# First batch of a graph attention layer: order and queues of the loads of weights, edges and bias

### Which function is being tuned?

```python
# x (8,1500,64), adj (8,1500,1500) of 0/1, H=4 heads, D=16
feats   = einsum('bnf,hfo->bhno', x, kernel)
f_self  = einsum('bnf,hfd->hbnd', x, attention_kernel)
f_other = einsum('bnf,hfd->hbdn', x, attention_kernel_2)
scores  = einsum('hbnd,hbdm->hbnm', f_self, f_other)
m       = leaky_relu(adj * scores, 0.2) / sqrt(16) + where(adj == 0, -1e9, 0)
attn    = softmax(m, axis=-1) * (adj != 0)          # per head, 1500 x 1500
y       = relu(einsum('bhnm,bhmo->bhno', attn, feats) + bias)
out     = layernorm(x + y, axis=-1)
```

### What does the change do?

The six weight transfers, all issued by ACT before, are divided: the half `k = 0` on ACT's queue, the half `k = 1` on SP's, behind x and ahead of the edges. SP then waits until all six have landed before it issues the first two blocks of edges, and waits for the three first parts of the projection (`first_part[0]`) before it issues the other two. The load of the bias moves from ACT to SP, behind the edges and ahead of the turns. ACT runs one small exponential ahead of its first copies, and VectorE waits for it at the end of its memsets; the memset of `ones` moves to the front. The stacks are read on ACT's queue before and after.

```diff
--- before.py
+++ after.py
@@ -195,6 +195,7 @@
         normed = sem("normed")
         pads = sem("pads")
         x_pads = sem("x_pads")
+        exp_ready = sem("exp_ready")
         mask_pads = sem("mask_pads")
         ident_ready = sem("ident_ready")
         vals_init = sem("vals_init")
@@ -231,6 +232,14 @@
                                          parts_dram[k, c0:c0 + HF, :].rearrange("(i r d) n -> r d i n", r=RG, d=D)[r]
                                          ).then_inc(stacks_in, 16)
 
+        def load_weights(engine, k):
+            rows = slice(k * F, (k + 1) * F)
+            for c, w in enumerate((w_self, w_other)):
+                engine.dma_start(w_proj[rows, k, c * HF:(c + 1) * HF].rearrange("f (h d) -> f h d", h=H),
+                                 w.rearrange("h f d -> f h d")).then_inc(weights_in, 16)
+            engine.dma_start(w_val[rows, k * HF:(k + 1) * HF].rearrange("f (h d) -> f h d", h=H),
+                             w_feat.rearrange("h f d -> f h d")).then_inc(weights_in, 16)
+
         def batches(batch):
             for b in range(B):
                 batch(b, b % 2, first=b == 0, last=b == B - 1)
@@ -269,8 +278,15 @@
             sp.sem_inc(stored[1], 32)
             sp.wait_ge(x_pads, XB)
             load_x(0, 0)
+            sp.wait_ge(w_zeros, 2)
+            load_weights(sp, 1)
+            sp.wait_ge(weights_in, 96)
             for j in range(SJ):
+                if j == 2:
+                    sp.wait_ge(first_part[0], NS)
                 load_edges(0, 0, j)
+            sp.dma_start(bias_rep[:, :],
+                         bias.rearrange("a b h d -> (a b) (h d)").broadcast_to([P, HF])).then_inc(bias_in, 16)
             for j in range(SJ):
                 sp.wait_ge(mask_made, j + 1)
                 turn(0, 0, j)
@@ -707,17 +723,9 @@
             act.sem_inc(numer_free, 1)
 
             act.wait_ge(w_zeros, 2)
-            for k in range(2):
-                rows = slice(k * F, (k + 1) * F)
-                act.dma_start(w_proj[rows, k, 0:HF].rearrange("f (h d) -> f h d", h=H),
-                              w_self.rearrange("h f d -> f h d")).then_inc(weights_in, 16)
-                act.dma_start(w_proj[rows, k, HF:2 * HF].rearrange("f (h d) -> f h d", h=H),
-                              w_other.rearrange("h f d -> f h d")).then_inc(weights_in, 16)
-            for k in range(2):
-                act.dma_start(w_val[k * F:(k + 1) * F, k * HF:(k + 1) * HF].rearrange("f (h d) -> f h d", h=H),
-                              w_feat.rearrange("h f d -> f h d")).then_inc(weights_in, 16)
-            act.dma_start(bias_rep[:, :],
-                          bias.rearrange("a b h d -> (a b) (h d)").broadcast_to([P, HF])).then_inc(bias_in, 16)
+            load_weights(act, 0)
+            act.wait_ge(pads, 1)
+            nc.scalar.activation(nwt[:, 0:1], ones[:, 0:1], ACT.Exp).then_inc(exp_ready, 1)
 
             def take_xT(src, r):
                 return nc.scalar.copy(xT[:, 3 * r:3 * r + 3, :], src[:, 0:3 * P].rearrange("f (j n) -> f j n", n=P))
@@ -808,6 +816,7 @@
         def _(dve):
             dve.sem_inc(big_read, 2)
             dve.sem_inc(pv_done, PROBS)
+            dve.memset(ones[:, :], 1.0).then_inc(pads, 1)
             for p in range(XB):
                 dve.memset(x_sb[p][64:P, NT - 1, :], 0.0).then_inc(x_pads, 1)
             for w in (w_proj[:, :, :], w_val[:, :]):
@@ -818,7 +827,7 @@
                 dve.memset(vals[p][:, :, :, D:D + 1], 1.0).then_inc(vals_init, 1)
             for m in (norm, row_max, row_tmp):
                 dve.memset(m[:, :], 0.0).then_inc(pads, 1)
-            dve.memset(ones[:, :], 1.0).then_inc(pads, 1)
+            dve.wait_ge(exp_ready, 1)
 
             def norms(buf, r, n, flags):
                 dve.wait_ge(misc_full, n)
```

### Where does the old version spend its time?

The page is one execution under the profiler, slowest core; times in us unless marked ns, Lnnn a source line. Parts: engine busy times, 40 slices in busy tenths (PEclk is TensorE's granted clock), DMA queues, the critical chain, the costliest instruction groups (busy, mean ns, idle before and its releaser), DMA issues.

```text
span 810.3 us, 18757 instructions
## 1 busy us (share of the span) xinstructions
PE 754.6 (93%) x7260; PEld 249.5 (31%) x7260; DVE 724.4 (89%) x1337; ACT 669.0 (83%) x1293; POOL 311.9 (38%) x423
## 2 busy tenths in 40 slices
PE   4199999999999999999999999999999999999991
PEld 3033233332333333332333323333333323323330
DVE  3298999899998999899998999989999899999991
ACT  2289888888888888898888889888888988898891
POOL 3024513344425236154333444352361543442134
PEclk9699999999999999999999999999999999999996
DMA  9898696358992698856984679726878569744000
GB/s 257 183 258 182 207 220 166 123 100 243 244 221 60 163 182 236 201 117 203 164 202 149 118 230 262 211 62 117 224 228 216 91 190 169 213 153 71 4 21 21
DMA packets 195726, 135.39 MB, mean 167 GB/s; under 512 B 177488, under 2 KB 177488, under 8 KB 195632
## 3 DMA queue, kind: packets, MB, share of 16 engines
q1 hardware_dynamic: 192800, 131.65, 66.0%
q10 hardware_dynamic: 2832, 2.49, 1.8%
HBM read 87.79 MB, written 9.36 MB: 120 GB/s over the span
## 4 chain that ended last, share of the span: by engine, by line
PE 74%; DVE 18%; issue 4%; ACT 1%; DMA 1%; POOL 1%; ACTq 1%; POOLq 0%; DVEq 0%
PE z L563 36%; PE numer L600 31%; DVE z L886 15%; PE misc L498 3%; PE misc L538 2%; PE misc L504 1%; DMA w_val<-in_L_gnn_kernel 1%; PE misc L491 1%; ACT probs L794 1%; PE z L498 1%; DVE norm L826 1%; DVE mean L900 0%; ACTq L714 0%; ACT proj L728 0%; POOLq L110 0%
## 5 line engine op out<-in xcount | busy, mean ns | idle before, releaser
L886 DVE SCALAR_TENSOR_TENSOR z<-z,maskT 128x512 f32<-128x512 f32 (+1 forms) x1152 | 694.0, 675 | 50.6 <-PE z L563 49.6
L794 ACT ACTIVATE probs<-z 128x512 f32<-128x512 f32 (+1 forms) x1152 | 622.0, 592 | 107.4 <-PE z L563 88.7
L563 PE MATMUL z<-self_st,other_st 64*128 64x512 f16 (+1 forms) x2304 | 403.5, 379 | 25.4 <-issue 17.4
L600 PE MATMUL numer<-probs,vals 128*32 128x256 f32 (+1 forms) x4608 | 356.7, 385 | 0.6
L563 PEld LDWEIGHTS z<-self_st,other_st 64*128 64x128 f16 x2304 | 112.7, 93 | 339.2 <-ACT probs L794 207.8
L372 POOL TENSOR_SCALAR mask<-edges 128x1500 int16<-128x1500 f32 x96 | 138.4, 1441 | 43.1 <-DMA edges<-in_adj 36.2
L600 PEld LDWEIGHTS numer<-probs,vals 128*32 128x32 f32 x4608 | 93.6, 108 | 155.6 <-ACT probs L794 86.8
L406 POOL TENSOR_TENSOR sums<-sums,rden 128x256 f32<-128x256 f32 x24 | 14.9, 620 | 284.1 <-DVE rden L897 284.1
L425 POOL TENSOR_SCALAR mean<-mean 128x4 f32<-128x4 f32 x24 | 5.4, 226 | 126.9 <-DVE mean L900 126.9
L397 POOL TENSOR_TENSOR part<-proj,part 128x512 f16<-128x512 f32 x21 | 23.8, 1160 | 0.0
L498 PE MATMUL misc<-xT,w_proj 128*128 128x512 f32 (+1 forms) x56 | 23.7, 525 | 0.0
(11 more groups left out here) (64 smaller groups left out, 197.2 us busy)
## 6 DMA issues: line engine op xcount, KB each, us to landing
edges<-in_adj SPq DMA_DIRECT2D x88, 750.0 KB, 6.3
parts_dram<-part SPq DMA_DIRECT2D x14, 384.0 KB, 4.4
self_st<-parts_dram SPq DMA_DIRECT2D x56, 96.0 KB, 3.3
other_st<-parts_dram SPq DMA_DIRECT2D x56, 96.0 KB, 4.1
edges<-in_adj SPq DMA_DIRECT2D x8, 468.8 KB
x_sb<-in_x SPq DMA_DIRECT2D x8, 352.0 KB
out<-cent SPq DMA_DIRECT2D x8, 352.0 KB
maskT<-mask SPq DMA_TRANSPOSE x96, 4.3
```

The costliest lines, as they stand in the source:

```text
L563: return nc.tensor.matmul(z[:, v % BUFS, 0:WIDTH[st]], other_st[par][rows, h // RG, c * P:(c + 1) * P], self_st[par][rows, h // RG, st * W ...
L600: m = nc.tensor.matmul(numer[h * OW:(h + 1) * OW, cols], vals[par][:, c, h, :], probs[:, g % PROBS, h, cols], start=c == 0 and half == 0, ...
L794: nc.scalar.activation(slot, bank, ACT.Exp, scale=LOW).then_inc(expd, 1)
L886: nc.vector.scalar_tensor_tensor(bank, bank, FLOOR, maskT[(par + st) % 2][:, c, 0:WIDTH[st]], ALU.max, ALU.mult).then_inc(masked, 1)
```

### How long did it take before?

| what | before |
|---|---|
| median of the runs | 812.71 us |
| the profiled execution | 812.01 us, its span 810.3 us |
| PE busy | 754.6 us (93%) |
| DVE busy | 724.4 us (89%) |
| ACT busy | 669.0 us (83%) |
| POOL busy | 311.9 us (38%) |
| granted clock of TensorE, mean | 0.981 |
| chain that ended last | PE 74%, DVE 18%, issue 4% |

### Faster or slower?

Run time went up by 0.56%.

| | before | after |
|---|---|---|
| median of 8 runs | 812.79 us (812.49 to 813.79) | 817.76 us (814.03 to 819.71) |
| ratio | | 1.0056, 95% interval 1.0039 to 1.0073 |
| the profiled execution | 812.01 us, span 810.3 us | 817.57 us, span 815.8 us |
| granted clock, mean | 0.981 | 0.973 |

What follows compares the result with a forecast made beforehand. The prediction sized only the start, up to the first scores at 36.85 us, where turns and stack reads share the DMA engines: first unit at 34.5 us, so 812.7 - 2.3 = 810.4 us, other terms nothing; range 807.0 to 815.0 us.

Steps and rivals of the forecast that it cites:

- The change acts on the start alone: Whole kernel: only the first scores at 36.85 us move; what follows is paced by the engines and stays as it was.
- The weights land near 7.5 us: Start: projection and parts come 7 us sooner, second part issued near 13.4 us, stack reads near 18 us: 5.5 us gained.
- The turns fall into the stack reads: Start: about 6 us of turns' DMA time falls into stack reads already holding 90.5% of the 16 engines for 11.3 us.
- free overlap: Start: if turns and stack reads overlapped freely, the first unit would start near 31 us.
- mere addition: Start: if turns and stack reads only added up, the first unit would start near 38 us.
- the middle: Start: first unit at 34.5 us, taken between near 31 us and near 38 us; 2.3 us less for the kernel.
- Its 6 us for the turns: Start: the DMA time of the turns of the masks, put at about 6 us.
- The strongest way to the other side: Start: DMA nearly idle until 8 us, late turns starve, first mask product near 39.5 us, 815.4 us; slower by over 0.2%: 0.23.

### Why the kernel became slower, and what was wrong in the prediction

**The main cause.** The change left the 16 DMA engines, which move the data, partly idle early on, and pushed that work into a stretch in which they were full. Until the first 128x512 block of scores of the first batch (the first unit) no other engine is busy for long. They have to move the edges, the four masks turned by transposing transfers (the turns), the parts of the projection written to DRAM, and the stacks read back from them; attention starts when the last of these is in. The kernel before issued the edges at 2.56 us, while the weights trickled in, so edges and turns were mostly out of the way when the stack reads began: 4.88 MB in the first 18.6 us. With the weights first and two waits among the edges (for the landed weights ahead of all of them, for the first parts of the projection ahead of the last two blocks), the first two blocks left at 6.74 us and the other two at 12.72 us; 3.58 MB moved in those 18.6 us, and the missing 1.3 MB, mostly turns, ran beside the stack reads. These took 21.5 us in place of 13.3 us, and the first mask product came at 42.00 us in place of 37.54 us. The 7 us that the projection won were worth nothing.

With both waits taken out the kernel took 814.41 us, 3.4 us less than the changed one (817.76 us), with the weights landing as early; with either wait out alone it took 817.7 and 817.2 us. And the move alone, without anything else of the change (the four turns held in the kernel before until the stack reads begin), cost 7.7 us: 820.39 against 812.72 us. There the DMA engines had next to no work from 14 to 23.5 us (a share of 0.03, then 0.15, where the kernel before had 1.20 and 1.07).

What costs is mostly the work put off, and less that turns and stack reads meet: with the stack reads held until all turned masks were in, so that the two never met, the changed kernel took 816.81 us, only 1 us less. Plain addition comes near, as an estimate. The stack reads of the changed kernel begin at 18.6 us and take 13.3 us alone, four turns 6.2 us, and at least 0.5 MB of edges and parts were still to be moved (3.57 MB went from 18.6 to 40.1 us; the stacks are 1.54 MB and the turns at most as much), 1.2 us at the 409 GB/s of the kernel before at 7.5 to 11 us: 39.3 us. The first unit started at 40.15 us and the last turned mask was in at 42.00 us, so 1 to 3 us are left over for the meeting.

**It is all at the start.** From the first mask product to the end of the span every profiled execution takes the same time: 772.8 us before (810.3 - 37.54), and 772.7 to 773.3 us in all variants whose second x was in time. In the changed kernel it is 773.8 us, since TensorE waited for the second x. So nothing that acts behind the first mask product needs a term of its own, and neither does the granted clock of 0.50 (1.2 GHz), which both kernels show from 27 us until the first unit. The early exponential and the bias, now in SP's queue for 0.48 us ahead of the first turn, lie inside the start; neither was tried alone.

Point by point:

- *The change acts on the start alone, and what follows stays.* Right, to within 1 us.
- *The weights land near 7.5 us, the second part is issued near 13.4 us, the stack reads begin near 18 us: 5.5 us gained.* Right: the second part was issued at 13.46 us and the stack reads began at 18.63 us, 4.9 us gained. The weights were in earlier than forecast: SP, which waits for all six, issued edges at 6.74 us, and the projection at 7.56 us waited for ACT's copy of the turned x.
- *The turns fall into the stack reads; with free overlap the first unit would start near 31 us, with mere addition near 38 us; I take the middle, 34.5 us.* Here it failed. There was no overlap to halve: the first unit started at 40.15 us, 5.7 us later than forecast, and its mask product at 42.00 us; the kernel with turns and stack reads kept apart was no slower (816.81 against 817.76 us). The rows of the kernel before had said so: the turns alone kept the 16 engines at 120% and the stack reads alone at 90.5%. The middle of two bounds was a guess where one of them was already excluded.
- *If turns and stack reads only add up, the first unit starts near 38 us.* About 2 us too early, since the sum left out the edges and parts that were still moving when the stack reads began. Its 6 us for the turns hold: four take 6.2 us alone. A turn's packet did take longer beside stack reads (43 ns against 20 ns), but a packet's time includes its waiting beside others, and it adds little to the sum: two of the four turns left out brought back 1.9 us, near the 3.1 us that they take alone less some 1.4 us for the load of the second x, which moved in beside the stack reads.
- *The strongest way to the other side: engines nearly idle until 8 us, late turns starving behind the stacks, first mask product near 39.5 us, 815.4 us.* That is what happened, 2.5 us worse, and a slower kernel had been given a chance of 0.23. Its time compared a mask product (39.5 us) with the first scores before (36.85 us); against the first mask product before (37.54 us) the sum is 814.7 us, and as it stood it lay outside the stated range. The second x, queued behind the turns, was overlooked; the wait for it adds about 0.6 us (1.9 us from the first mask product to TensorE's turn of it, against 1.3 us).

The Trainium skill, "DMA: Bandwidth & Descriptors", section "Issuing engines are not separate DMA queues", says that transfers started by different engines run on the same 16 DMA engines and interleave, and that a second issuing engine saves only the time of issuing. The runs agree: with SP's turns and ACT's stack reads under way together the kernel took 817.76 us, and with the one held until the other was done 816.81 us, so the two issuing engines brought no overlap.

The Trainium skill, "SBUF — State Buffer", section "Door 1: The DMA port swizzle (why `[64,N]` ≈ `[32,N]`)", gives 104 GB/s as measured for a transfer of 1 MiB that touches only partitions 0 to 15. Each of the 16 stack reads here writes 16 partitions and 96 KB, at different places, and several are under way at once: the trace of the kernel before has 123 GB/s for them (1.64 MB in 13.35 us) and 144 GB/s in their fullest stretch (24.2 to 34.8 us). So the trace is above that figure, and no run here shows such a transfer alone.

**What stays open.** With both waits out 1.7 us are still lost, and with the stack reads kept apart besides 3.2 us. The edges leave 2.6 us later than before in both, and the parts land beside the turns (8.2 us from issue to landing in the first, against 3.9 us), but how the rest splits between the two wasn't tried. Nor does a later edge cost just its delay: with the parts' wait out, edges 1.5 us earlier, by taking the weights' wait out too, brought 3.3 us. In the two profiled executions 1.0 us of it is the projection, which took 5.46 us in the one and 4.41 us in the other; whether the medians hold it too isn't shown. Bytes moved by 18.6 us don't rank the kernels either: without the wait for the parts 3.96 MB had moved by then, against 3.58 MB, and the kernel was as slow. And of the eight times expected of the runs only two came out within their ranges (with the stack reads behind the turns, and without the wait for the weights alone). The direction and the meeting point of the cause are shown; a sum that gives each variant's time is not.

### What carries over to other kernels?

Before you bring a stage forward, ask which resource ends it last: where the DMA share is at or near full from the first microseconds to the first unit, an order of loads that leaves it idle early is paid for later. Here that outweighed a projection 7 us earlier. In this kernel the large edges did best at the very front, with the small weights trickling in beside them. Add up full DMA engines and don't average them with free overlap, and put into the sum whatever is still moving when the stretch begins.

### What did the hardware show that was not expected?

**Small packets beside large ones.** A packet of a turning DMA took 43 ns in place of 20 ns while the other queue moved stack reads; the stack reads' own packets stayed at 221 ns. That is from the kernel before with its turns held back (an execution 3.0 us above its median); the changed kernel from 18.6 to 40.1 us gives 39 ns (0.573 x 21.5 us x 16 / 5009, some packets of edges included) and 232 ns (0.596 x 21.5 us x 16 / 883). So the small packets bear nearly all of the waiting, and a mask that needs many of them lands late. Side by side the transfers as a whole cost at most about 1 us more than one after the other (817.76 us against 816.81 us).

**TensorE at two speeds under the same granted clock.** TensorE's six float32 turns of x (products with the identity) took 1.54 us in the changed kernel's profile and 0.88 us in that of the kernel with the second x moved ahead, and the first projections followed suit (in that kernel, then in the changed one):

```profile
5.35 0.88 PE L507 MATMUL z<-ident,x_sb 128*128 128x128 f32 x6 [0.87 <-DMA x_sb<-in_x]
6.94 1.31 PE L514 MATMUL z<-xT,w_proj 128*128 128x512 f32 x3 [0.71 <-ACT xT L731]
```

```profile
5.36 1.54 PE L507 MATMUL z<-ident,x_sb 128*128 128x128 f32 x6 [0.89 <-DMA x_sb<-in_x]
7.56 1.19 PE L514 MATMUL z<-xT,w_proj 128*128 128x512 f32 x1 [0.66 <-ACT xT L731]
```

The granted clock of 5 to 9 us is 1.00 (2.4 GHz) in both, and the engine had done the same 12 products of the identity before, in 2.82 us. Over the ten profiled executions the eight products of the projection took from 2.82 to 5.49 us (4.31 us in the kernel before, 4.50 us in the changed one). With the projection ahead of everything such a difference moves the parts by 2.3 us (first part issued at 10.42 against 12.73 us) and so the order in which transfers meet. It may be a reason for the scatter of the variants (814.0 to 819.7 us after, 812.5 to 813.8 us before); only one execution of each was profiled, so this isn't shown.
